# The mean and variance of x summed on ScalarE, and the second batch in another order

**Trace summary.** The page is one execution under the profiler, slowest core; times in us unless marked ns, Lnnn a source line. Parts: engine busy times, 40 slices in busy tenths (PEclk is TensorE's granted clock), DMA queues, the critical chain, the costliest instruction groups (busy, mean ns, idle before and its releaser), DMA issues.

```text
span 798.7 us, 14806 instructions
## 1 busy us (share of the span) xinstructions
PE 755.4 (95%) x5279; PEld 371.1 (46%) x5279; DVE 734.7 (92%) x1397; ACT 523.6 (66%) x1241; POOL 409.5 (51%) x408
## 2 busy tenths in 40 slices
PE   6997889899999999999999999999999999999977
PEld 3453344344544444454444445444444544444443
DVE  6899999899998999999999999999999999999897
ACT  5788574775847567585756758575675857574644
POOL 1664954554635446463545646354564635457532
PEclk9999999999999999999999999999999999999999
DMA  9884675867577775756767685676858567474542
GB/s 312 299 173 111 130 128 156 151 160 146 130 156 152 172 153 148 161 118 174 147 171 154 146 162 123 172 147 167 156 149 158 124 172 147 113 158 107 93 66 106
DMA packets 288195, 121.21 MB, mean 152 GB/s; under 512 B 263581, under 2 KB 264297, under 8 KB 288121
## 3 DMA queue, kind: packets, MB, share of 16 engines
q1 hardware_dynamic: 287984, 120.17, 66.5%
q10 hardware_dynamic: 136, 0.10, 0.0%
HBM read 38.38 MB, written 16.84 MB: 69 GB/s over the span
## 4 chain that ended last, share of the span: by engine, by line
DVE 59%; ACT 28%; issue 6%; PE 5%; DMA 2%; POOL 0%; DVEq 0%; ACTq 0%; SPq 0%; POOLq 0%
ACT q L651 15%; DVE v_split L979 6%; DVE yhat L994 5%; DVE kT L961 5%; DVE y_stats L1069 5%; ACT kq_split L655 5%; DVE yhat L1064 5%; DVE att_twice L1051 4%; DVE yhat L987 4%; DVE xh_split L814 3%; DVE xin L1059 3%; DVE v L974 3%; DVE x_stats L799 3%; DVE h L999 3%; ACT h L619 2%
## 5 line engine op out<-in xcount | busy, mean ns | idle before, releaser
L1305 PE MATMUL bank<-wq_hi,xT 128*128 128x512 f16 x512 | 157.1, 382 | 5.2 <-DVE v L974 5.1
L1305 PE MATMUL bank<-wo_hi,hT 128*128 128x512 f16 x512 | 156.1, 380 | 4.4 <-DMA hT<-xh_split 2.6
L1305 PE MATMUL bank<-wv_hi,xT 128*128 128x512 f16 x504 | 153.8, 382 | 3.5 <-DVE yhat L1064 3.5
L448 POOL TENSOR_TENSOR kq_split<-kT,kq_split 128x512 f16<-128x512 f32 x64 | 80.8, 1269 | 129.2 <-ACT kq_split L638 129.1
L1305 PE MATMUL bank<-xT,wk_hi 128*128 128x512 f16 x480 | 142.8, 379 | 0.0
L651 ACT ACTIVATE q<-q,q_bias 128x64 f32<-128x64 f32 x512 | 128.6, 334 | 16.5 <-DVE q_bias L1009 16.4
L631 ACT ACTIVATE kT<-kT,k_bias 128x512 f32<-128x512 f32 x64 | 45.7, 715 | 132.1 <-DVE k_bias L970 132.1
L452 POOL TENSOR_TENSOR kq_split<-q,kq_split 128x512 f16<-128x512 f32 x64 | 74.3, 1160 | 100.2 <-ACT kq_split L655 100.2
L444 POOL TENSOR_TENSOR xh_split<-h,xh_split 128x512 f16<-128x512 f32 x60 | 75.4, 1268 | 49.5 <-ACT xh_split L626 49.5
L1305 PE MATMUL bank<-wq_lo,xT 128*128 128x512 f16 x256 | 97.6, 381 | 0.0
L1305 PE MATMUL bank<-wo_lo,hT 128*128 128x512 f16 x256 | 97.3, 380 | 0.0
(11 more groups left out here) (203 smaller groups left out, 1376.0 us busy)
## 6 DMA issues: line engine op xcount, KB each, us to landing
xin<-in_x SPq DMA_DIRECT2D x15, 1024.0 KB, 5.3
out<-xin SPq DMA_DIRECT2D x15, 1024.0 KB, 5.0
mod_all<-mod_rows_scratch SPq DMA_DIRECT2D x15, 512.0 KB, 4.4
mask_raw<-in_mask_BxSx_fk SPq DMA_DIRECT2D x16, 256.0 KB, 5.6
xin<-in_L_cond_W_emb SPq DMA_DIRECT2D x2, 1024.0 KB, 14.6
xin<-in_x SPq DMA_DIRECT2D x4, 256.0 KB, 3.8
h<-in_L_cond_Wk SPq DMA_DIRECT2D x4, 256.0 KB, 5.7
q<-in_L_cond_Wv SPq DMA_DIRECT2D x1, 1024.0 KB, 8.6
```

What stands on the lines that cost most here:

```text
L448: nc.gpsimd.tensor_tensor(k_split[:, f, LO], kT[:, f, :], k_split[:, f, HI], ALU.subtract).then_inc(klo_ready, 1)
L1305: last = nc.tensor.matmul(dst, left, right, start=(n == 0), stop=(n == len(pairs) - 1))
```

**Timings so far.**

| what | value |
|---|---|
| time, median of 3 runs | 800.88 us (800.86 to 801.61) |
| the profiled execution's own time | 800.67 us |
| its span | 798.7 us |
| TensorE (PE) busy | 755.4 us, 95% |
| VectorE (DVE) busy | 734.7 us, 92% |
| ScalarE (ACT) busy | 523.6 us, 66% |
| GpSimd (POOL) busy | 409.5 us, 51% |
| chain that ended last | DVE 59%, ACT 28%, issue 6%, PE 5%, DMA 2% |

**Task.**

```python
def _ln(x, w, b):
    m = jnp.mean(x, axis=-1, keepdims=True)
    v = jnp.mean((x - m) ** 2, axis=-1, keepdims=True)
    return (x - m) * jax.lax.rsqrt(v + EPS) * w + b

xn = _ln(x, ln_w, ln_b)
q = xn @ Wq + bq
k = xn @ Wk + bk + (1.0 - src_mask) * -1000000.0
q = jax.nn.softmax(q.reshape(b, t, h, dh), axis=-1)
k = jax.nn.softmax(k.reshape(b, t, h, dh), axis=1)
v = ((xn @ Wv + bv) * src_mask).reshape(b, t, h, dh)
att = jnp.einsum('bnhd,bnhl->bhdl', k, v)
y = jnp.einsum('bnhd,bhdl->bnhl', q, att).reshape(b, t, d)
emb_out = (jax.nn.silu(emb) @ W_emb + b_emb)[:, None, :]
scale, shift = jnp.split(emb_out, 2, axis=2)
hh = _ln(y, ln2_w, ln2_b) * (1.0 + scale) + shift
return x + jax.nn.silu(hh) @ W_out + b_out
```

**Modification.** From the third batch on, the mean and the variance of x come from two passes of ScalarE with an accumulator: a copy scaled by minus a constant that sums to the (negative) scaled mean, and a square with that mean as bias that sums to the variance. GpSimd makes the factor and the offset from these sums with four operations in place of five. VectorE's statistics of x stay for the first two batches only. In the second batch the four engines work in another order, and GpSimd instead of ScalarE scales the output weight.

```diff
+            def rstd_of_x(n):
+
+                pool.wait_ge(xhat_ready, NT * n)
+                pool.wait_ge(xmean_ready, NT * (n - 1))
+                nc.gpsimd.tensor_tensor(x_neg[:], x_mean[:], x_unroot[:], ALU.mult).then_inc(xneg_ready, 1)
+                pool.wait_ge(xsquare_ready, NT * (n - 1))
+                nc.gpsimd.tensor_tensor(x_var[:], x_square[:], x_eps[:], ALU.add).then_inc(xvar_ready, 1)
                 pool.wait_ge(xvar_ready, n)
-                nc.gpsimd.tensor_tensor(x_root[:], x_var[:], half_power[:], ALU.pow).then_inc(xroot_ready, 1)
-                pool.wait_ge(xroot_ready, n)
-                nc.gpsimd.tensor_tensor(x_rstd[:], x_root[:], x_scale[:], ALU.mult).then_inc(xrstd_ready, 1)
+                nc.gpsimd.tensor_tensor(x_rstd[:], x_var[:], half_power[:], ALU.pow).then_inc(xrstd_ready, 1)
                 pool.wait_ge(xneg_ready, n)
-                nc.gpsimd.tensor_tensor(x_off[:], x_root[:], x_neg[:], ALU.mult).then_inc(xrstd_ready, 1)
+                pool.wait_ge(xrstd_ready, 2 * n + 3)
+                nc.gpsimd.tensor_tensor(x_off[:], x_rstd[:], x_neg[:], ALU.mult).then_inc(xrstd_ready, 1)
...
                 weight_low("q", wq_scaled, wq_hi, wq_lo, wvqlo_ready)
                 k_low(0, 0)
                 k_low(0, 1)
-                rstd_of_x(1)
+                rstd_of_x1()
                 k_low(0, 2)
                 k_low(0, 3)
                 for t in range(NT):
                     x_low(1, t)
                 for t in range(NT):
                     q_low(0, t)
-                weight_low("o", wo_raw, wo_hi, wo_lo, wolo_ready)
+                pool.wait_ge(wscale_ready, 4)
+                for f in range(NF):
+                    nc.gpsimd.tensor_tensor(wo_raw[:, f, :], wo_raw[:, f, :], w_scale["o"].to_broadcast([P, D]),
+                                            ALU.mult).then_inc(wscaled_ready, 1)
+                rstd_of_x(2)
                 k_low(1, 0)
                 k_low(1, 1)
-                rstd_of_x(2)
                 k_low(1, 2)
                 rstd_of_y(0)
                 k_low(1, 3)
                 for t in range(NT):
                     x_low(2, t)
-                pool.wait_ge(bias_loaded, 16 * 3)
-                residual(0)
+                weight_low("o", wo_raw, wo_hi, wo_lo, wolo_ready)
 
             def body(i):
                 if i > 1:
@@ -501,10 +525,13 @@
                     h_low(i - 1, t)
                 for t in range(NT):
                     q_low(i, t)
-                    if t == (NT - 1 if i == 1 else 0) and i + 2 < B:
-                        rstd_of_x(i + 2)
+                    if i == 1:
+                        pool.wait_ge(bias_loaded, 16 * 3)
+                        residual(0, (t,))
                 if i < B - 1:
                     residual(i)
+                if i + 2 < B:
+                    rstd_of_x(i + 2)
                 if i == B - 2:
...
+            def x_sums(n):
+
+                act.wait_ge(x_loaded[n % NX], 16 * ((n + NX - 1) // NX))
+                for t in range(NT):
+                    if n < 4:
+                        act.wait_ge(xplo_ready, NT * (n - 2) + t + 1)
+                    else:
+                        act.wait_ge(xlo_ready, xlo_count(n - 1, t))
+                    nc.scalar.activation(xhat[:, t, :], xin[:, n % NX, t, :], ACT.Copy, scale=-X_ROOT / D,
+                                         accum_out=x_mean[:, t:t + 1]).then_inc(xmean_ready, 1)
+                for t in range(NT):
+                    act.wait_ge(xmean_ready, NT * (n - 2) + t + 1)
+                    nc.scalar.activation(xhat[:, t, :], xin[:, n % NX, t, :], ACT.Square, scale=X_ROOT, bias=x_mean[:, t:t + 1],
+                                         accum_out=x_square[:, t:t + 1]).then_inc(xsquare_ready, 1)
...
-                if n < 2:
-                    pass
-                elif n < 4:
-                    act.wait_ge(xplo_ready, NT * (n - 2) + t + 1)
-                else:
-                    act.wait_ge(xlo_ready, xlo_count(n - 1, t))
+                if n >= 2:
+                    act.wait_ge(xsquare_ready, NT * (n - 2) + t + 1)
...
                 att_high(0)
                 q_exp_high(0, 3)
                 att_low_across(0)
-                weight_hi("o", wo_raw, wo_hi)
-                weight_scaled("o", wo_raw, wo_raw)
-                k_parts(1)
-                for t in range(NT):
-                    x_split_high(2, t)
+                x_sums(2)
+                k_exp(1, 0)
+                k_exp(1, 1)
+                k_high(1, 0)
+                k_exp(1, 2)
+                k_high(1, 1)
+                k_exp(1, 3)
+                k_high(1, 2)
+                k_high(1, 3)
+                for f in range(NF):
+                    act.wait_ge(wscaled_ready, NF * 3 + f + 1)
+                    nc.scalar.activation(wo_hi[:, f, :], wo_raw[:, f, :], ACT.Copy).then_inc(whi_ready, 1)
+                x_split_high(2, 0)
+                x_split_high(2, 1)
+                v_high(1, 0)
+                x_split_high(2, 2)
+                v_high(1, 1)
+                x_split_high(2, 3)
 
             def body(i):
                 if i == 1:
-                    v_high(1, 0)
-                    v_high(1, 1)
                     half_tanh(0, 0)
                     half_tanh(0, 1)
                     v_high(1, 2)
@@ -746,6 +792,7 @@
                     att_low_across(i)
                     mask_penalty(i + 1)
                 if i + 2 < B:
+                    x_sums(i + 2)
...
             def result(j, t, banks):
-                if t == 0:
-                    dve.wait_ge(xres_ready, NT * (j + 1))
+                dve.wait_ge(xres_ready, NT * j + t + 1)
                 dve.wait_ge(out_done, NT * j + t + 1)
                 half = xin[:, j % NX, t, :]
                 nc.vector.scalar_tensor_tensor(out=half, in0=banks[t][:], scalar=unscale["o"], in1=half,
@@ -1126,9 +1172,6 @@
                 for t in range(NT):
                     y_out(0, t)
                 for t in range(NT):
-                    x_statistics(2, t)
-                x_moments(2)
-                for t in range(NT):
                     y_statistics(0, t)
                 for t in range(NT):
                     y_moment(0, t)
@@ -1139,20 +1182,20 @@
                 v_out(1, 0)
                 centred(0, 2)
                 centred(0, 3)
+                v_out(1, 1)
+                v_low(1, 0)
                 modulated(0, 0)
                 modulated(0, 1)
-                v_out(1, 1)
-                v_low(1, 0)
+                v_out(1, 2)
                 modulated(0, 2)
                 modulated(0, 3)
-                v_out(1, 2)
                 v_low(1, 1)
                 v_out(1, 3)
+                silu(0, 0)
+                silu(0, 1)
                 v_low(1, 2)
-                silu(0, 0)
+                q_out_max(1, 0)
                 v_low(1, 3)
-                silu(0, 1)
-                q_out_max(1, 0)
                 silu(0, 2)
                 silu(0, 3)
                 q_out_max(1, 1)
@@ -1165,7 +1208,7 @@
 
             def body(i):
                 more = i + 1 < B
-                early, further = more and i > 1, i + 2 < B
+                early = more and i > 1
                 centred(i - 1, 0)
                 centred(i - 1, 1)
                 k_out(i, 0)
@@ -1188,23 +1231,14 @@
                 modulated(i - 1, 3)
                 if early:
                     x_low(i + 1, 3)
-                if further:
-                    x_statistics(i + 2, 0)
                 v_out(i, 0)
                 silu(i - 1, 0)
-                if further:
-                    x_statistics(i + 2, 1)
                 v_out(i, 1)
                 silu(i - 1, 1)
                 v_low(i, 0)
-                if further:
-                    x_statistics(i + 2, 2)
                 v_out(i, 2)
                 silu(i - 1, 2)
                 v_low(i, 1)
-                if further:
-                    x_statistics(i + 2, 3)
-                    x_moments(i + 2)
                 v_out(i, 3)
                 silu(i - 1, 3)
                 v_low(i, 2)
@@ -1228,10 +1262,6 @@
                     attention_low(i)
                     result(i - 1, 1, LOW)
                     q_inverse(i)
-                    if i == 1:
-                        for t in range(NT):
-                            x_statistics(3, t)
-                        x_moments(3)
                     result(i - 1, 2, LOW)
                     result(i - 1, 3, LOW)
                 else:
```

More of the change, by code:

```diff
@@ L16 @@
 X_SCALE = 2.0 ** 10
+X_ROOT = 1 / (X_SCALE * math.sqrt(512))
 EXP_SHIFT = 12 * math.log(2.0)
@@ L125, in attention_kernel @@
         x_neg, x_off = sb("x_neg", [P, NT]), sb("x_off", [P, NT])
+        x_mean, x_square = sb("x_mean", [P, NT]), sb("x_square", [P, NT])
+        x_eps, x_unroot = sb("x_eps", [P, NT]), sb("x_unroot", [P, NT])
         minus_scale = sb("minus_scale", [P, NT])
@@ L203, in attention_kernel @@
```

(27 more changed lines are left out.)

**Estimate beforehand.** The prediction took TensorE to bound the kernel, so only its waits could be won: 800.9 - 8.5 (middle batches) - 5 (second batch) = 787.4, say 788 us, range 783 to 798 us.

**Effect.** Change in run time: -2.4%.

The kernel after takes 781.87 us (median of 4 runs, 781.05 to 781.92) against 800.99 us (800.86 to 801.61) of the kernel before in the same rounds: a ratio of 0.9757, 95% interval 0.9741 to 0.9774, 19.1 us less. The profiled execution took 781.84 us with a span of 779.9 us, 18.8 us less than before.

A forecast was written before the change was run, and what follows sets the result against it.

The forecast's parts named there:

- TensorE bounds the kernel, only its waits can be won: Whole kernel: TensorE, busy for 755.4 of 798.7 us, sets the time, so the change can win only what TensorE waits.
- 8 to 9 us in the middle batches: Middle batches: nearly all of TensorE's 9.2 us of waits for the attention matrix's low parts come back.
- The two tiles of statistics behind v's low part bring about 1.5 us against a wait of 0.8 us: VectorE, middle batch: two of four statistics tiles stand before the attention matrix; removing them saves 1.5 us against 0.8 us waited.
- The sums fit into ScalarE's gap of 6.08 us, k's exponentials come 1.5 to 2 us late, and this costs little: ScalarE, each batch: passes of 5.7 us and about 2 us around GpSimd's power; the next wait, 2.9 us, absorbs the lateness.
- About 5 us in the second batch: Second batch: of 7.7 us of TensorE's waits for v and the turned h, about 5 come back; h's transposes remain last.
- The way to the other side: ScalarE and GpSimd: x sums, normalising and k's exponentials run 1.5 us beyond the gap in 13 batches, giving about 811 us.

**Why the prediction was wrong.**

**The main cause of the measured gain.** In a middle batch of the kernel before, TensorE was late because VectorE's in-order path to the attention matrix was too long. The time from one batch's attention products to the next's was 46.53 us, where TensorE working without a stop needs 45.32 us. With the change it works without a stop in most of these batches (busy for 200.00 of the 200 us from 400 to 600 us). That gives 13.0 us in the 13 periods behind the third batch, and 5.7 us more come up to there. The path got shorter in two places.

- VectorE waits in each batch until ScalarE delivers the first high part of v. Behind that wait two statistics and the moments were taken off. With these alone put back the kernel took 788.7 us in place of 781.9 us, and the period was 46.03 us, 0.71 us longer.
- Ahead of it VectorE makes k's bias, from which ScalarE goes through k's exponentials to v's high part without a stop, so a later bias makes VectorE's wait end later. The sums delay k's exponentials on ScalarE, so that GpSimd's first low part of k no longer starts just ahead of VectorE's low part of x, and this goes from 1.33 to 0.69 us. With the sums left out the kernel took 786.9 us, and the period was 45.74 us, 0.42 us longer.

Together these are 1.13 of the 1.21 us, which leaves little for the third thing that changed in these batches, the new place of GpSimd's operations for x.

**"TensorE bounds the kernel, only its waits can be won."** This held, but for the restarts named below. With two statistics a batch back on VectorE, in front of its wait for v's high part, the period stays at 45.32 us, and TensorE is busy throughout.

**"8 to 9 us in the middle batches."** This is the step that failed, a term too small: 13.0 us measured where the sum had 8.5 us. I priced the middle batches by the one wait that the profile named, 9.2 us for the attention matrix's low part. Of that 7.7 us came back (1.5 us in two waits are left from 160 to 750 us). Two things were missing. The waits listed for the attention products as "issue", 3.6 us in twelve, end just after VectorE's last low part of v (435.88 us in the batch I had read, TensorE starts at 435.99 us), so they hang on the same path and went too: 2.9 us in eleven from 160 to 750 us, of which 0.5 us are left. And 0.77 + 0.19 us of recorded waits in such a batch stand beside a period that fell by 1.21 us. The other 0.25 us are inside TensorE's busy time, which fell from 755.4 to 751.8 us in all; I put them down to the restart, as the first matmul after a wait shows its full 0.38 us where a following one adds 0.22 us. The run with the sums left out fits: one wait of 0.25 to 0.27 us in a batch, and a period 0.42 us longer. That is argued from the records, no run isolates it.

**"The two tiles of statistics behind v's low part bring about 1.5 us against a wait of 0.8 us."** The place was right and was shown: the two ahead of it are free (779.9 us with them put back), the two behind it cost 6.8 us. The size was wrong: without the statistics the SiLU runs beside GpSimd and grows from 0.68 us to 0.98 and 1.20 us, so only 0.7 us a batch are gained there. Alone this would not have covered the 1.2 us.

**"The sums fit into ScalarE's gap of 6.08 us, k's exponentials come 1.5 to 2 us late, and this costs little."** The durations were nearly right: 5.3 us of passes where I had 5.7, 2.0 us of waiting. But I looked for a cost only. Without the sums the kernel is 5.0 us slower; by the profiles 3.4 us of that are in the 13 periods, and 1.5 us behind the start of the last attention products, where no sums are made and the cause is open. What brings the 3.4 us is an engine that I had not followed: GpSimd starts k's low part when the exponentials allow it, and where that falls relative to VectorE's operations decides how long those take. Two runs with one added wait for GpSimd, which moves that operation, support this against the exponentials' lateness as such: it gave 2.1 us of the 5.0 us in the kernel without sums, and 2.0 us in the kernel before. The period follows the length of VectorE's stretch from the low part of x to k's bias: against the kernel after, 0.47 us longer with the sums left out, the period 0.42 us longer; 0.29 and 0.22 us with the wait added; and with the wait added to the kernel before, 0.20 us shorter, the period 0.22 us shorter. The added wait did not clear the stretch, as it moved GpSimd's operation onto the maximum of k, which takes 0.61 us there and 0.33 us in the kernel after; no run takes this last collision away.

**"About 5 us in the second batch."** Near in size, 5.7 us up to the third batch, but partly by luck. Only 2.7 of the 5.1 us of waits for v stood in the second batch, the other 2.4 us in the third. All of them and the 2.6 us for the turned h went, where I had the h staying as the last wait; in their place stand 2.0 us for v's low part and 2.8 us for the attention matrix. In sum TensorE's waits between the first and the third batch's attention products fell by about 4.9 us. The clock has a share as well: after such waits TensorE was granted 0.65 from 96 to 100 us in the kernel before and 0.72 from 116 to 122 us in the kernel after. With only the middle batches changed and the first two left in the old order 3.3 us came all the same, 2.1 of them ahead of anything that this edit changed on VectorE, so the part of the new order is not shown.

**The way to the other side** (a chain of ScalarE and GpSimd that outlasts the gap by 1.5 us a batch) did outlast it by about as much, and cost nothing, because ScalarE still waited 1.25 us for VectorE's bias of k behind it.

**The range**, 783 to 798 us, had its lower end at 783 us because I took the wait that the profile names as all that a batch can give. The better bound was at hand: TensorE's own work in a batch, without its waits and their restarts, against the period of 46.53 us.

**What to carry to other kernels.**

Where an engine that is nearly always busy waits a little in every round, measure the round's period and compare it with that engine's uninterrupted work; the named wait is only part of what can be won. An operation on a busy in-order engine is free ahead of a wait that another engine ends, as long as nothing that this other engine needs comes behind the operation; behind the wait it costs, here 0.7 us for 1.5 us of work, as its neighbours changed length too. So move work across such a wait before moving it to another engine. When GpSimd and VectorE both work on SBUF tiles, a shift of one by a few tenths of a microsecond changes the other's durations; look at the durations of the same instruction in both traces, not only at who waits for whom.

**What the runs showed of the hardware.**

A VectorE operation with two SBUF inputs that starts while a GpSimd operation runs is held until about that one's end: the low part of x, begun 0.37 us behind the start of GpSimd's 1.16 us, took 1.33 us in place of 0.69 us and ended 0.54 us behind it. The other way round it is GpSimd's that is stretched, from 1.16 to 1.53 us, with VectorE's 0.75 us unchanged. In the timelines read VectorE's scaling of v, which reads one operand from PSUM, kept 0.72 to 0.75 us and the statistics of x 0.68 to 0.69 us. The Trainium skill, page "SBUF — State Buffer", section "SBUF: two separate sides", says that the port pair these two engines share is an exclusive lock that whichever operation starts first keeps for its whole length, and counts VectorE operations with two SBUF inputs among those that take it, against a GpSimd operation that reads SBUF. The rows above agree, in both directions.

Removing work from one engine made the kernel slower by 5.0 us, 3.4 us of it in the middle batches, and putting two statistics a batch back on the engine that is busy for 92% of the span did not slow it. In the middle batches both come from where operations fall, with TensorE's order and work unchanged.

TensorE's clock differed between kernels at the same place of the program. Behind a wait of 2.77 us in the second batch the granted clock was 0.72 from 116 to 122 us in the kernel after, with 0.50 (the level of 1.2 GHz) from 118 to 120 us, and 1.00 over the same time with two statistics put back on VectorE; the period to the third batch was 50.29 and 48.63 us.
